# Twelve-sublayer decoder on one core: three-pass attention in groups of four batches, and the maxima handed in by ScalarE

### Which function is being tuned?

```python
def _L2_attn_ref(x, Wqkv_w, Wqkv_b, out_w, out_b):
    ...
    q, k, v = (qkv[:, :, 0], qkv[:, :, 1], qkv[:, :, 2])
    mask = jnp.triu(jnp.full((S, S), NEG, dtype=x.dtype), 1)
    context = _self_attention(q, k, v, mask)
    for _ in range(REPETITIONS - 1):          # REPETITIONS = 3
        context = _self_attention(context, k, v, mask)
    out = context.reshape(B, S, D_MODEL) @ out_w.T + out_b
```

### Which lines change?

Unit starts in the three-pass attention become 8 times 4(3(b//4)+r)+b%4: four batches run pass 0, then the same four pass 1, then pass 2, then the next four. There are 48 places, all of them taken; a batch's passes still start 32 slots apart. The slots at which the queries and keys of a pair are projected and stacked are moved for the attentions without rope, gate and cross part. In all self attentions, and for the cross part, ScalarE issues the transfers of MT, right behind its own copy to MT, and waits for that copy first; SyncE no longer issues them. The functions are renamed and otherwise the same.

```diff
-        rows = sorted((L * (b if reps == 1 else 3 * b + 4 * r), b, r) for b in range(16) for r in range(reps))
+        rows = sorted((L * (b if reps == 1 else 4 * (reps * (b // 4) + r) + b % 4), b, r) for b in range(16) for r in range(reps))
...
-        self.Q, self.KP, self.V = (-30, -20, -13) if cross else (-29, -20, -19) if rope else (-29, -27, -19) if gate else (-29, -24, -19)
-        self.QSTK, self.KSTK = (-26, -17) if cross else (-26, -21) if reps > 1 else (-14, -20) if gate else (-20, -14)
+        self.Q, self.KP, self.V = (-30, -20, -13) if cross else (-29, -20, -19) if rope else (-29, -27, -19) if gate else (-25, -18, -19)
+        self.QSTK, self.KSTK = (-26, -17) if cross else (-20, -15) if reps > 1 else (-14, -20) if gate else (-20, -14)
...
-    def sp_self_shift(self, e, u):
+    def act_self_shift(self, e, u):
...
-    def sp_cross_shift(self, e, u):
+    def act_cross_shift(self, e, u):
...
         u = self.at(g, self.MBT)
         if u is not None:
             self.act_mt(e, self.nm * u)
+            self.act_self_shift(e, u)
         u = self.at(g, self.CMBT)
         if u is not None and self.cross:
             self.act_mt(e, 2 * u + 1)
+            self.act_cross_shift(e, u)
...
-        u = self.at(g, self.MBT)
-        if u is not None:
-            self.sp_self_shift(e, u)
-        u = self.at(g, self.CMBT)
-        if u is not None and self.cross:
-            self.sp_cross_shift(e, u)
```

### What did one profiled run look like?

The page is one execution under the profiler, slowest core; times in us unless marked ns, Lnnn a source line. Parts: engine busy times, 40 slices in busy tenths (PEclk is TensorE's granted clock), DMA queues, the critical chain, the costliest instruction groups (busy, mean ns, idle before and its releaser), DMA issues. The chain is left out here.

```text
span 4495.9 us, 86703 instructions
## 1 busy us (share of the span) xinstructions
PE 3469.9 (77%) x30682; PEld 2221.6 (49%) x30682; DVE 2808.7 (62%) x7618; ACT 2087.8 (46%) x4656; POOL 1180.0 (26%) x2276
## 2 busy tenths in 40 slices
PE   5886898886887668737999999766994558858992
PEld 2443454453555447713444445333552445648992
DVE  4884675355786565625777777457774477865563
ACT  2664665223443435514666666443562034425661
POOL 2322221021111234521111110124321242133565
PEclk9987998797998769958999999767996579979996
DMA  5323331033221322212111110132322050022332
GB/s 96 54 36 55 54 56 22 14 93 47 35 33 16 60 66 73 77 31 36 33 34 33 32 31 17 24 62 43 56 46 67 13 158 19 5 85 77 108 95 67
DMA packets 317479, 231.39 MB, mean 51 GB/s; under 512 B 45379, under 2 KB 300960, under 8 KB 317004
## 3 DMA queue, kind: packets, MB, share of 16 engines
q1 hardware_dynamic: 304124, 199.36, 22.4%
q0 software_dynamic: 12928, 26.50, 2.0%
HBM read 68.43 MB, written 55.53 MB: 28 GB/s over the span
## 5 line engine op out<-in xcount | busy, mean ns | idle before, releaser
L1350 ACT ACTIVATE PT<-ps 128x512 f32<-128x512 f32 (+1 forms) x1600 | 812.0, 559 | 517.5 <-PE ps L1410 267.4
L1300 DVE TENSOR_REDUCE M<-ps 128x2 f32<-128x512 f32 x1024 | 655.5, 684 | 282.1 <-PE ps L1284 253.2
L1263 PE MATMUL ps<-SKB 49*128 49x256 bf16 (+2 forms) x3584 | 434.0, 280 | 171.1 <-DMA SKB<-HH 74.3
L1297 DVE TENSOR_REDUCE M<-ps 128x3 f32<-128x384 f32 x768 | 390.6, 550 | 188.4 <-PE ps L1281 122.4
L1445 PE MATMUL ps<-PT,VA 128*9 128x256 f32 (+1 forms) x7168 | 452.8, 372 | 1.5 <-ACT PT L1350 1.0
L1390 PE MATMUL ps<-SKB 51*128 51x256 bf16 (+2 forms) x3584 | 366.0, 270 | 94.2 <-DMA SKB<-MT 76.1
L3715 ACT ACTIVATE SKB<-ps,SKB 128x128 f32<-128x128 f32 x1032 | 295.3, 370 | 254.5 <-PE ps L3635 253.1
L1263 PEld LDWEIGHTS ps<-SKB 48*128 48x128 bf16 (+1 forms) x3584 | 138.3, 95 | 473.5 <-issue 165.8
L3777 DVE COPY SKB<-SKB 128x1028 f32 (+1 forms) x258 | 187.5, 727 | 233.2 <-PE ps L3644 203.2
L607 POOL TENSOR_TENSOR FF<-FF,HH 128x512 f32<-128x512 f32 (+1 forms) x118 | 128.6, 1090 | 608.5 <-ACT HH L596 608.2
L3635 PE MATMUL ps<-SKB 128*128 128x128 f32 x2064 | 285.6, 283 | 0.0
(11 more groups left out here) (487 smaller groups left out, 6778.2 us busy)
## 6 DMA issues: line engine op xcount, KB each, us to landing
SKB<-HH SPq DMA_DIRECT2D x1224, 64.0 KB
SKB<-HH SPq DMA_DIRECT2D x576, 32.0 KB
PT<-L_sorted_rows SPq DMA_DIRECT2D x258, 64.0 KB
L_sorted_results<-SKB SPq DMA_DIRECT2D x258, 64.0 KB
SKB<-in_L3f_w SPq DMA_DIRECT2D x32, 256.0 KB, 3.5
L_sorted_rows<-TV SPq DMA_DIRECT2D x2, 4032.0 KB, 29.1
SKB<-scratch SPq DMA_DIRECT2D x2, 2048.0 KB, 11.0
SKB<-in_L1f_w SPq DMA_DIRECT2D x16, 256.0 KB, 3.0
```

What stands on the lines that cost most here:

```text
L1263: k = e.matmul(self.mx_bank(m + i)[:, o:o + n], K.QS[self.set(c)][64 * i:64 * i + rows, s, 256 * bb + 128 * qt:256 * bb + 128 * qt + 128], ...
L1297: k = e.tensor_reduce(K.M3[n % 2][:, hh, 0:3], mx[:, 0:384].rearrange("p (a k) -> p a k", a=3), axis=AX.X, op=ALU.max)
L1300: k = e.tensor_reduce(K.M3[n % 2][:, hh, 0:2], mx.rearrange("p (a k) -> p a k", a=2), axis=AX.X, op=ALU.max)
L1350: e.activation(K.PT[:, x % 4, n * i:n * i + n], self.st_bank(x, i)[:, 0:n], ACT.Exp, bias=0.0, scale=self.scale).then_inc(*self.exp.inc())
```

### How long did it take before?

| what | before |
|---|---|
| median of 3 runs | 4498.02 us (4483.73 to 4508.81) |
| profiled execution, its own time | 4497.87 us |
| its span | 4495.9 us |
| granted TensorE clock, mean | 0.856 |
| TensorE matmul, busy | 3469.9 us (77%) |
| TensorE weight load, busy | 2221.6 us (49%) |
| VectorE, busy | 2808.7 us (62%) |
| ScalarE, busy | 2087.8 us (46%) |
| GpSimd, busy | 1180.0 us (26%) |

### What did the forecast say?

No engine was taken as full where the change acts: a slot is a loop of TensorE with VectorE and ScalarE, with a few extra waits. The sum was 4498 - 32 - 55 + 64 = 4475 us, range 4412 to 4535 us.

### Did it help?

The kernel now needs 0.85% more time.

The kernel takes 4535.36 us after the change (median of 10 runs, 4529.49 to 4542.82) against 4499.11 us before (median of 10, 4483.73 to 4508.81): a ratio of 1.0085, 95% interval 1.0072 to 1.0098. It is 0.85% slower, where 0.5% faster was forecast.

The account below looks back on a forecast made before the run.

Parts of the forecast that it names:

- The filled places: Three-pass attention: filling holes in the order gains 20 us early and 12 us late, together 32 us.
- The transfers leave at once: Over the kernel, MT transfers issued by ScalarE leave at once, gaining 55 us of TensorE's 87 us of waits.
- What ScalarE pays: Self units: issuing ahead of the next exponentials delays the loop about 0.8 us, 80 times, costing 64 us.
- the forecast's second and third terms: MT transfers leaving at once, 55 us gained over the kernel; ScalarE issuing them in self units, 64 us lost.
- The prediction's own case for a slower kernel: All units: 20 us of MT waits go, issues cost 141 us; 4587 us, or 4530 half hidden; slower by over 0.5%: 0.25.
- issues that cost nothing: Whole kernel: if issuing costs ScalarE next to nothing, the time is about 4415 us; no chance given.

Follow-up runs that it names:

- the experiment: The kernel after the change, with its new order of units kept but SyncE issuing the transfers of MT again in every sublayer: 4443.63 us, ratio 0.9869 to the kernel before.

### Why was the prediction wrong, and what costs the time?

The main cause of the loss is that ScalarE issues the transfers of MT. With the new order of units kept and SyncE issuing them again, the kernel took 4443.6 us instead of 4535.4 us: 92 us. The new order alone, with its new slots for stacking, is a gain of 61 us (ratio 0.9869, interval 0.9842 to 0.9896), and ScalarE issuing in the old order alone is a loss of 1.3% (4564.2 us). The two parts of the change pull in opposite directions, and the issues win.

By stage, from the start of the first maximum to that of the last, in us. All columns but the first have the new order:

| | before | SyncE issues both | one from each | ScalarE issues both (the change) | ScalarE, one slot later |
|---|---|---|---|---|---|
| rope attention, layer 0 | 280.8 | 283.3 | 287.1 | 296.4 | 300.5 |
| attention with cross part | 355.3 | 355.0 | 343.4 | 346.4 | 349.1 |
| attention with gate, layer 1 | 374.1 | 370.8 | 372.9 | 375.5 | 377.5 |
| three passes | 912.3 | 850.4 | 868.2 | 896.7 | 854.4 |
| rope attention, layer 2 | 250.2 | 249.9 | 253.9 | 276.9 | 273.1 |
| whole kernel, median | 4499.1 | 4443.6 | 4459.8 | 4535.4 | 4499.2 |

**The filled places.** The prediction took 32 us for the places in the order that were empty and are filled: 20 us for the early ones, from the 26 maxima that were missing in 100 us, and 12 us for the late ones. The direction was right, the size was half of it: with the new order alone the three passes are 62 us shorter. The starts of the units tell more. From the first to the fourth it was 90.6 us and is 46.3 us, and the last start came 90.8 us after the third before it and now comes 48.2 us after: 87 us from the two ends. The stretch between them grew from 718 to 742 us, a loss of 24 us for which the prediction had no term. At the early places it allowed less than the 29 us of its own working, and they gave 44 us; the clock rose there with the density, from 0.72 to 0.96 in the window from 2000 to 2100 us, which then held 100 maxima instead of 63. For the late places it read a window that ends at 2800 us, and held that maxima pass at full rate around the first of them. That place is the gap between the maxima of two units, from 2803 to 2819 us, so the window has no empty place in it and could not price one.

**The transfers leave at once.** The prediction took back 55 us of the 87 us that TensorE waited for MT, as SyncE's queue was held to delay the transfers. This is the step that failed. With the new order and SyncE issuing, these waits are 46.6 us; with ScalarE issuing they are 54.2 us: nothing came back. The 87 us held 41.4 us in the three passes, and there the new order alone brought them to nothing, so the gain was counted once for the filled places and again for the transfers. In the old order ScalarE's issuing did help in that stage, from 41.4 to 22.4 us. Seven of its 48 pairs of transfers had left 1.4 to 2.8 us after the copy to MT had ended, and 29 of the 41.4 us were waits for these seven; but they also needed 2.9 to 5.2 us from issue to the end of their last packet, where the median pair needed 2.2 us. Issued by ScalarE all left 0.03 us after it, and seven still needed over 4 us. And in the attentions with rope and with the gate the waits rose, from 23.3 to 38.8 us, so that the whole kernel kept 71.3 of its 87.2 us.

**What ScalarE pays.** The prediction had this mechanism, 0.64 us an issue ahead of the next exponentials, and took 80 times 0.8 us. In the three passes it is 46 us in 48 units, 0.97 us each, near the 0.8. Against the issue it set 0.53 us of idle time, which stood a slot behind the one in which MT is made; in that one ScalarE had none between the exponentials. The trace shows the cost: ScalarE copies MT, waits for that copy, issues for 1.27 us with nothing under way, and the next exponentials start 3.64 us after the last ones instead of 2.22 us; TensorE then stands 1.13 us. Over the three passes TensorE's waits for exponentials grew from 21.7 to 65.4 us by it. With both issues one slot later, behind exponentials, the stage took 854.4 us, so that waiting for its own copy and issuing in the fullest slot were together nearly all of the 46 us. What was mis-sized is the rest of the kernel: in the rope attention of layer 2 it is 27 us in 16 units, 1.7 us each, and in that of layer 0 13 us. With SyncE issuing in these two alone the kernel took 4492.4 us, 43 us less. Only the attention with a cross part gained, 8.6 us.

In the rope attentions there is a second cost that the prediction had not named: TensorE's matmuls wait 11.1 us for MT in layer 2, where they wait 1.0 us with SyncE issuing, and issuing one slot later made it 17.5 us and saved but 4 us of the stage. In one unit the pair was issued at 3285.38 us, among seven stacking transfers that SyncE issued from 3284.85 us on; its last packet ended 5.7 us later, and TensorE waited for it until 3292.22 us. Five of this stage's 16 pairs needed over 4 us, and five in the old order with ScalarE issuing. None did in the three kernels in which SyncE issues both, and none with one transfer from each, where ScalarE's own leaves just as early but SyncE still waits for MT before it goes on to its stacking transfers; TensorE then had no wait for MT in the stage at all. So a likely reason is that SyncE, no longer held by that wait, issues the stacking transfers ahead of it, and the small transfers land late beside them. The kernel with one from each is the nearest to a test of it, but it also halves what ScalarE issues. The Trainium skill states in DMA: Bandwidth & Descriptors, section Issuing engines are not separate DMA queues, that transfers issued by different engines end up on the same 16 DMA engines and interleave. The 5.7 us of that pair, on ScalarE's queue beside SyncE's transfers, against the median of 2.2 us, agree with it.

By the same section of the Trainium skill, issuing from several engines saves only the issuing time of the sequencer. In the new order, with SyncE issuing, every pair of the three passes left 0.03 us after its copy had ended, so there was none of SyncE's time to save in that stage, and 1.27 us a unit on ScalarE was to pay.

**The sum.** Forecast: -32 - 55 + 64 = -23 us. Measured: -61 for the order and +92 for the issues with their effect on the waits for MT, where the forecast's second and third terms together make +9. These two give +31 and the change measured +36, as the kernel before took 4499.1 us beside the change and 4504.6 us beside the experiment. In the old order the issues cost 60 us. The difference to 92 lies for the most part in the three passes, 27 us there and 46 us here, and these 19 us match the 19 us of waits for MT that ScalarE's issuing saved there in the old order, of which the new order leaves nothing to save. The prediction's own case for a slower kernel named 4530 us, close to what came, but not by its working: it had 32 us for the order and lost more at the issues than was measured, and its terms with half of the delay hidden make 4516 us (as 4498 - 32 - 55, for issues that cost nothing, is 4411 and not 4415 us). That case was right that few of the waits would go.

**What stays open.** Part of the gain of the new order is eaten by three places, one a group, where second-pass outputs and the next keys and queries are stacked in the same slots and a unit takes 32 us instead of 17. Moving the keys and queries behind them gave 17 us for the kernel (4518.1 us) where 27 to 42 us had been expected, since other units then waited for MT. One issue from each engine cost 16 us of the 92, the second 76 us. By stage the three passes pay 18 and 29 us, the two rope attentions 8 and 32 us, where the late pairs come with the second alone, and 11.5 us of what the first costs is hidden by the gain in the attention with the cross part; why that one gains is not shown. Neither is what the wait for the copy and what the full slot cost by themselves, and no kernel has the new slots for stacking with the old order.

### What carries over to other kernels?

Moving an issue off a busy queue pays only as far as the queue is what the transfer waits for: compare when the source is ready, when the transfer is issued, when it lands and when it is wanted, unit by unit, before taking the sum of the waits as the gain. And where another part of the change acts on the same waits, take them once: here the new order alone removed the 41 us in the stage that it reorders. An engine inside a tight loop is a costly place to issue from, most of all right behind a wait for its own last instruction, in the slot where it has the least room; one slot later, behind work that is still running, the same two issues cost 4 us in the three passes instead of 46. A wait in a queue may also hold other transfers back to good effect: in the rope attention of layer 2 pairs landed late only in kernels whose SyncE no longer waited for MT there. Where a change has two parts, time each alone: here one gave 61 us and the other took 92.

### What was not expected of the hardware?

An issue of a transfer on ScalarE's queue (0.62 us each) runs beside ACTIVATEs that were handed in before it: an exponential started at 2723.65 us, the issue at 2723.76 us, and the next exponential, which stands ahead of the issue in the program, at 2724.14 us, before the issue had ended. Behind a wait for ScalarE's own copy the same two issues took 1.35 us out of the engine. The page's busy time of ScalarE shows none of this: 2087.8 us before, 2086.8 us after, with the kernel 38 us longer in its span.
